# Layer 1 of a feature-cross network: six pair tiles of up to 126 rows and one leftover tile in three roles, all of them split into high and low parts

**Profiler page.** The page is one execution under the profiler, slowest core; times in us unless marked ns, Lnnn a source line. Parts: engine busy times, 40 slices in busy tenths (PEclk is TensorE's granted clock), DMA queues, the critical chain, the costliest instruction groups (busy, mean ns, idle before and its releaser), DMA issues.

```text
span 656.2 us, 11214 instructions
## 1 busy us (share of the span) xinstructions
PE 636.5 (97%) x2940; PEld 501.2 (76%) x2940; DVE 552.8 (84%) x1384; ACT 507.4 (77%) x1723; POOL 455.5 (69%) x416
## 2 busy tenths in 40 slices
PE   3989999999999999999999999999999999999998
PEld 1666757777778878788777888878777888888887
DVE  3798879799998988898899888979799898987880
ACT  1666758788888788788888878878887887878971
POOL 7775886979887786876878687777779774552320
PEclk9999999999999999999999999999999999999999
DMA  4654358231405050240504214050321405000000
GB/s 117 147 130 105 90 149 238 46 103 29 120 14 135 4 140 8 40 110 12 138 3 91 57 33 116 8 141 3 71 78 24 124 9 137 2 4 2 2 0 1
DMA packets 64909, 45.65 MB, mean 70 GB/s; under 512 B 36437, under 2 KB 47647, under 8 KB 64846
## 3 DMA queue, kind: packets, MB, share of 16 engines
q1 hardware_dynamic: 54335, 40.25, 23.1%
q0 software_dynamic: 5120, 1.32, 2.6%
q10 hardware_dynamic: 5391, 3.37, 1.8%
HBM read 38.47 MB, written 5.22 MB: 67 GB/s over the span
## 4 chain that ended last, share of the span: by engine, by line
PE 81%; DVE 9%; POOL 4%; issue 3%; ACT 2%; DMA 1%; DVEq 0%; POOLq 0%; ACTq 0%
PE ybank L555 18%; PE ybank L557 18%; PE ybank L556 18%; PE l1bank L514 7%; PE aux L603 5%; PE gbank L531 5%; DVE scaled L1040 4%; DVE added L1046 2%; PE l1bank L507 2%; PE l1bank L505 2%; PE l1bank L506 2%; ACT prod L790 1%; PE gbank L448 1%; POOL pairs L390 1%; POOL rows L379 1%
## 5 line engine op out<-in xcount | busy, mean ns | idle before, releaser
L790 ACT ACTIVATE prod<-ybank,x0pos 128x128 f32<-128x128 f32 x1536 | 416.9, 387 | 56.6 <-DVE added L1046 33.5
L555 PE MATMUL ybank<-w2h,x1h 128*128 128x512 f32 (+1 forms) x640 | 263.5, 412 | 3.9 <-DVE x1l L958 2.3
L557 PE MATMUL ybank<-w2h,x1l 128*128 128x512 f32 (+1 forms) x640 | 247.0, 386 | 0.0
L556 PE MATMUL ybank<-w2l,x1h 128*128 128x512 f32 (+1 forms) x640 | 246.7, 385 | 0.0
L1040 DVE SCALAR_TENSOR_TENSOR scaled<-ybank,x0pos,scaled 128x128 f32<-128x128 f32 x704 | 198.6, 341 | 49.5 <-PE ybank L557 49.3
L379 POOL DMA_INDIRECT rows<-in_table,ids x150 | 172.9, 1153 | 38.0 <-issue 33.4
L398 POOL TENSOR_TENSOR both<-scaled,added 128x512 f32<-128x512 f32 x63 | 81.7, 1297 | 124.3 <-DVE added L1046 124.2
L1046 DVE TENSOR_TENSOR added<-prod,added 128x512 f32<-128x512 f32 x192 | 155.5, 810 | 3.8 <-ACT prod L790 1.6
L555 PEld LDWEIGHTS ybank<-w2h,x1h 128*128 128x128 f32 x640 | 120.2, 188 | 37.2 <-DVE scaled L1040 8.1
L556 PEld LDWEIGHTS ybank<-w2l,x1h 128*128 128x128 f32 x640 | 120.3, 188 | 25.1
L557 PEld LDWEIGHTS ybank<-w2h,x1l 128*128 128x128 f32 x640 | 120.1, 188 | 23.4
(11 more groups left out here) (102 smaller groups left out, 389.2 us busy)
## 6 DMA issues: line engine op xcount, KB each, us to landing
pairs<-x0t SPq DMA_DIRECT2D x90, 234.0 KB
x0t<-x0per SPq DMA_DIRECT2D x45, 78.0 KB
factor<-x0t SPq DMA_DIRECT2D x45, 78.0 KB
gram<-in_f ACTq DMA_DIRECT2D x3, 832.0 KB, 6.1
rows<-in_table,ids POOLq DMA_INDIRECT x150
pairs<-x0t SPq DMA_DIRECT2D x15, 156.0 KB
x0diag<-x0pos SPq DMA_DIRECT2D x120, 10.0 KB
bounce<-rows SPq DMA_DIRECT2D x15, 80.0 KB, 1.6
```

What stands on the lines that cost most here:

```text
L555: nc.tensor.matmul(out, x1h[:, p, pos], high, start=True, stop=False)
L556: nc.tensor.matmul(out, x1h[:, p, pos], low, start=False, stop=False)
L557: nc.tensor.matmul(out, x1l[:, p, pos], high, start=False, stop=True).then_inc(y_ready, 1)
L790: done = nc.scalar.activation(prod[:, n % PRODS, j * M:(j + 1) * M], ybank[q % RING][:, j * M:(j + 1) * M], ACT.Copy, scale=x0pos[:, p, i, ...
```

**Starting point.**

| what | value |
|---|---|
| median of 3 runs | 657.23 us (656.9 to 658.05) |
| the profiled execution | 657.96 us, its span 656.2 us |
| TensorE busy | 636.5 us (97% of the span), 2940 matmuls |
| VectorE busy | 552.8 us (84%) |
| ScalarE busy | 507.4 us (77%) |
| GpSimd busy | 455.5 us (69%) |
| chain of waits, by engine | PE 81%, DVE 9%, POOL 4%, issue 3%, ACT 2%, DMA 1% |
| granted TensorE clock | full in all 40 slices |

**Computes.**

```
e = stack(tbl_f[ids[:, f]] for f in 0..38)            # 512 x 39 x 16
x0 = xk = e
for W in [f0, f1, f2]:                                # (39*39)x128, (128*39)x128, (128*39)x128
    z = einsum('bfd,bgd->bfgd', x0, xk)               # all pairs, position by position d
    xk = einsum('bpd,pm->bmd', z.reshape(b, f*g, d), W)
    outs.append(xk)
h = concat([sum(concat(outs, axis=1), axis=-1), dense_ctx], axis=1)
h = relu(h @ W_top1 + b_top1); h = relu(h @ W_top2 + b_top2); y = h @ W_top3
```

**Patch.** The 780 pairs are laid out anew: four tiles of 126 rows, two of 117, and 42 leftover pairs as tile 6. The shifted copies start at other rows of a period of x0, which is written four times to DRAM by one transfer in place of four; the factor comes by two transfers in place of three; the leftovers and their factor have transfers of their own, which go in three runs of rows, and from group 4 on through a small DRAM buffer. From group 4 on all tiles are split. A full tile has three fp32r products as before. The leftover tile stands three times under itself (126 rows, its roles): a table of 0 and -1 per row makes its pairs full, full and low part, and its weights high, low and full, so that one fp32r product does for three. The low part is written over the pairs. The high parts have two buffers, one per use in turn, and are made ahead of ScalarE's first and fourth product of a tile, the low parts ahead of VectorE's second and fifth step. The products with the low parts go to the end of the slot, behind the gram product. ScalarE drains layer 1 behind its gram copy. The fold works in place, so that its own buffer falls away, and VectorE's first step of a tile waits for the whole fold two tiles back in place of its first operation. Groups 0 to 3 keep fp32 products, of seven tiles with the new rows.

```diff
-NS = (F0 + 1) // 2
-SPT = 3
-NK = -(-NS // SPT)
-PAIR_ROWS = [F0 * len(range(k, NS, NK)) for k in range(NK)]
-FACTOR_START = [-NK * j % F0 for j in range(SPT)]
-PER = SPT * F0 + NK - 1
-PERIODS = -(-PER // F0)
+SHIFTS = [30, 9, 19, 20, 28, 29]
+FACTOR_START, FACTOR_STEP = 30, 3
+TAIL = 9
+ROWS = 3 * F0 + TAIL
+NK = len(SHIFTS) + 1
+REST = NK - 1
+REST_RUNS = [(9, 18, 21), (9, 28, 11), (29, 9, 10)]
+NR = sum(n for *_, n in REST_RUNS)
+ROLES = 3
+FP32_ROWS = [ROWS] * 4 + [ROWS - TAIL] * 2 + [NR]
+PAIR_ROWS = [ROWS] * 4 + [ROWS - TAIL] * 2 + [ROLES * NR]
+PERIODS = 4
+PER = PERIODS * F0
+RUNS = len(REST_RUNS)
...
-SPLIT_FROM, SPLIT = 4, [0, 2, 4, 6]
-HIGH_BEFORE, LOW_BEFORE = 0, 1
-W1_SPLIT_IN = 6
+SPLIT_FROM, FULL = 4, [0, 1, 2, 3, 4, 5]
+SPLIT = FULL + [REST]
+HIGH_BEFORE, LOW_BEFORE = (0, 3), (1, 4)
+W1_SPLIT_IN, W1_LOW_IN = 6, GT * (SPLIT_FROM - 1) - 1
...
+        with nc.sbuf_tensor("pairs", [ROWS, 2, NK, 512], fp32) as pairs:
+            pass
+        pairs_low = sb("pairs_low", [ROWS, 2, NK, 512], fp32r)
...
-                for start in range(0, PER, F0):
-                    m = min(F0, PER - start)
-                    sp.dma_start(t["x0t"][p][start:start + m, cols],
-                                 x0per[0:m, p, some, :].rearrange("p b d -> p (b d)")).then_inc(x0t_in[p], 16)
-                sp.wait_ge(x0t_in[p], from_unit1(group, 16 * PERIODS))
-                for j, start in enumerate(FACTOR_START):
-                    sp.dma_start(factor[j * F0:(j + 1) * F0, p, cols], t["x0t"][p][start:start + F0, cols]
-                                 ).then_inc(factor_in[p], 16)
-                for k in range(NK):
-                    sp.dma_start(pairs[0:PAIR_ROWS[k], p, k, cols], t["x0t"][p][k:k + PAIR_ROWS[k], cols]
...
+                x0, x0t = x0per[0:F0, p, some, :].rearrange("p b d -> p (b d)"), t["x0t"][p]
+                sp.dma_start(x0t[0:PER, cols].rearrange("(a f) n -> f a n", f=F0),
+                             x0.unsqueeze(1).broadcast_to([F0, PERIODS, n * D])).then_inc(x0t_in[p], 16)
+                sp.wait_ge(x0t_in[p], from_unit1(group, 16))
+                whole = 3 * F0
+                sp.dma_start(factor[0:whole, p, cols], bass.AP(
+                    x0t.tensor, FACTOR_START * GB * D + first * D, [[FACTOR_STEP * GB * D, 3], [GB * D, F0], [1, n * D]])
+                    ).then_inc(factor_in[p], 16)
+                sp.dma_start(factor[whole:ROWS, p, cols], x0t[F0:F0 + TAIL, cols]).then_inc(factor_in[p], 16)
+                for k, start in enumerate(SHIFTS):
+                    sp.dma_start(pairs[0:PAIR_ROWS[k], p, k, cols], x0t[start:start + PAIR_ROWS[k], cols]
                                  ).then_inc(shifted_in[p][k], 16)
+                if group < SPLIT_FROM:
+                    load_runs(group, 1, pairs[0:NR, p, REST, cols], cols, shifted_in[p][REST])
+                    return
+                for side in range(2):
+                    at = side * NR
+                    for run in REST_RUNS:
+                        a, m = run[side], run[2]
+                        sp.dma_start(t["rest"][p][at:at + m, :], x0per[a:a + m, p, :, :].rearrange("p b d -> p (b d)")
+                                     ).then_inc(rest_out[p], 16)
+                        at += m
+                sp.wait_ge(rest_out[p], ((group - SPLIT_FROM) // 2 + 1) * 16 * 2 * RUNS)
+                sp.dma_start(pairs[0:ROLES * NR, p, REST, :], rest_of(p, 1)).then_inc(shifted_in[p][REST], 16)
+            def load_runs(group, side, to, cols, done):
+                at = 0
+                for run in REST_RUNS:
+                    a, m = run[side], run[2]
+                    sp.dma_start(to[at:at + m, :], t["x0t"][group % 2][a:a + m, cols]).then_inc(done, 16)
+                    at += m
...
+            def load_rest_factor(group):
+                sp.wait_ge(*multiplied(group - 1, REST))
+                if group < SPLIT_FROM:
+                    load_runs(group, 0, rest_factor[0:NR, :], slice(0, GB * D), rest_in)
+                else:
+                    sp.dma_start(rest_factor[:], rest_of(group % 2, 0)).then_inc(rest_in, 16)
...
-                if T > 0:
-                    pool.wait_ge(x2_ready, T)
-                nc.gpsimd.tensor_tensor(both[:], scaled[:, slot, :], added[:, slot, :], ALU.add).then_inc(joined, 1)
-                pool.wait_ge(joined, T + 3)
-                nc.gpsimd.tensor_tensor(both[:, 0:256], both[:, 0:256], both[:, 256:512], ALU.add).then_inc(folded, 1)
+                nc.gpsimd.tensor_tensor(scaled[:, slot, :], scaled[:, slot, :], added[:, slot, :], ALU.add
+                                        ).then_inc(joined, 1)
+                pool.wait_ge(joined, T + 1)
+                nc.gpsimd.tensor_tensor(scaled[:, slot, 0:256], scaled[:, slot, 0:256], scaled[:, slot, 256:512], ALU.add
+                                        ).then_inc(folded, 1)
                 pool.wait_ge(folded, T + 1)
                 if T >= GT:
                     pool.wait_ge(gram_ready, T - (GT - 1))
-                nc.gpsimd.tensor_tensor(x2[:, T % GT, :], both[:, 0:128], both[:, 128:256],
+                nc.gpsimd.tensor_tensor(x2[:, T % GT, :], scaled[:, slot, 0:128], scaled[:, slot, 128:256],
                                         ALU.add).then_inc(x2_ready, 1)
...
                     if group >= SPLIT_FROM and k in SPLIT:
-                        i = SPLIT.index(k)
-                        pe.wait_ge(w1l_ready, 1)
-                        pe.wait_ge(split_low, split_index(group, k) + 1)
-                        nc.tensor.matmul(l1bank[:], w1h[0:n, i, :], split_h[0:n, :], start=(k == 0), stop=False)
-                        nc.tensor.matmul(l1bank[:], w1l[0:n, i, :], split_h[0:n, :], start=False, stop=False)
-                        last = nc.tensor.matmul(l1bank[:], w1h[0:n, i, :], split_l[0:n, :],
-                                                start=False, stop=(k == NK - 1))
-                        if k < NK - 1:
-                            last.then_inc(split_used, 1)
+                        n, i, split = PAIR_ROWS[k], SPLIT.index(k), split_index(group, k)
+                        if k < REST:
+                            pe.wait_ge(split_high, split + 1)
+                            pe.wait_ge(w1l_ready, 1)
+                            nc.tensor.matmul(l1bank[:], w1h[0:n, i, :], split_h[0:n, split % 2, :],
+                                             start=(k == 0), stop=False)
+                            nc.tensor.matmul(l1bank[:], w1l[0:n, k, :], split_h[0:n, split % 2, :],
+                                             start=False, stop=False)
                         continue
+                    n = FP32_ROWS[k]
                     pe.wait_ge(*multiplied(group, k))
                     last = nc.tensor.matmul(l1bank[:], w1[0:n, k, :], pairs[0:n, p, k, :],
                                             start=(k == 0), stop=(k == NK - 1))
-                if ks[-1] == NK - 1:
+                if ks[-1] == REST and group < SPLIT_FROM:
                     last.then_inc(l1_full, 1)
+            def layer1_low(group, ks):
+                for k in ks:
+                    if k in SPLIT:
+                        pe.wait_ge(split_low, split_index(group, k) + 1)
+                        if k == REST:
+                            pe.wait_ge(w1_rest_ready, 1)
+                        n = PAIR_ROWS[k]
+                        nc.tensor.matmul(l1bank[:], w1h[0:n, SPLIT.index(k), :], pairs_low[0:n, group % 2, k, :],
+                                         start=False, stop=(k == REST)).then_inc(l1_full if k == REST else split_used, 1)
...
+                if T in SPLIT_IN:
+                    layer1_low(*LAYER1_IN[T])
...
-                    if n == HIGH_BEFORE and T in SPLIT_IN:
-                        high(*SPLIT_IN[T])
+                    if n == HIGH_BEFORE[0] and T == W1_SPLIT_IN:
+                        nc.scalar.copy(w1h[:, 0:len(FULL), :], w1[:, FULL[0]:FULL[-1] + 1:FULL[1] - FULL[0], :]
+                                       ).then_inc(w1h_ready, 1)
+                        nc.scalar.copy(w1h[:, len(FULL), :], w1[:, REST, :]).then_inc(w1h_ready, 1)
+                    if n in HIGH_BEFORE and HIGH_BEFORE.index(n) < len(SPLIT_IN.get(T, [])):
+                        high(*SPLIT_IN[T][HIGH_BEFORE.index(n)])
...
+            def split_free(engine, group, k):
+                n = split_index(group, k) - 2
+                if n < 0:
+                    return
+                if SPLIT[n % len(SPLIT)] == REST:
+                    engine.wait_ge(split_low, n + 1)
+                else:
+                    engine.wait_ge(split_used, split_products(n))
...
-                nc.scalar.copy(split_h[0:n, :], pairs[0:n, group % 2, k, :]).then_inc(split_high, 1)
+                nc.scalar.copy(split_h[0:n, split_index(group, k) % 2, :], pairs[0:n, group % 2, k, :]).then_inc(split_high, 1)
...
+                n, split = PAIR_ROWS[k], split_index(group, k)
```

(140 more changed lines are left out.)

56 lines of the change are left out of this document (34 added, 22 removed).

**Estimate beforehand.** TensorE was taken to bound the kernel where the change acts: 657.2 - 11.6 (cheaper products) + 4 (waits) = 649.6 us. It predicted 649.5 us, between 645.0 and 656.0; faster 0.86, same 0.04, slower 0.10.

**After the run.** The kernel now needs 1.2% more time.

The changed kernel takes 666.23 us (median of 4 runs, 663.45 to 667.0), the kernel before 657.62 us (4 runs): 1.0124 times as long, 95% interval 1.0093 to 1.0156. It is slower, by some 8.6 us.

What follows compares the result with a forecast made beforehand.

Steps and rivals of the forecast that it cites:

- TensorE's saving of 0.97 us per group, 11.6 us in all: TensorE, groups 4 to 15: fp32r products cut a group's product time from 5.34 to 4.37 us, about 11.6 us in all.
- VectorE at 94% would cost 0.3 us per group, 4 us in all: Twelve split groups: with VectorE at 94%, TensorE waits for banks or low parts some 0.3 us per group, 4 us.
- a group to last 39.5 us: Group length before the change, about 39.5 us, with VectorE busy 86.8% of it; 38.5 us expected after.
- the new transfers were counted as nothing, give or take 2 us: At the start: new transfers, copies and waits cost nothing, give or take 2 us.
- The strongest rival: VectorE becomes the limit; seven low products per group wait about 0.2 us each, 17 us, giving 662.6 us; slower 0.10.

**Why the prediction was wrong.**

The forecast was 649.5 us, faster by 7.7 us; the changed kernel took 666.2 us and is slower by 8.6. The forecast's sum took 11.6 us off for TensorE's cheaper products and added 4 us for waits.

**The main cause** is that two things ate the saving and more. The change put VectorE's and ScalarE's work so close to TensorE's that TensorE waits for them in many tiles, and it loaded the factor (what the shifted copies of x0 are multiplied by) with a transfer that lands about 4.5 us late and holds the pairs' transfers back. With the factor loaded by three transfers again the kernel took 661.4 us, with three pair tiles left as fp32 products 665.1, with both 654.7 us, against 657.6 to 658.6 us for the kernel before, run beside each.

**TensorE's saving of 0.97 us per group, 11.6 us in all, was right as a mechanism.** Products of fp32r start 0.23 us apart after the change as before it. Where the other engines keep up it comes out nearly as worked out: with three tiles unsplit and the factor by three transfers again, 0.46 us per group was expected, and from one chunk to the next (16 tiles, four groups) the gram products, one per tile, lie 153.43 us apart in place of 154.96, 0.38 us per group.

**The step that failed first: VectorE at 94% would cost 0.3 us per group, 4 us in all.** The 94% itself came out (291.97 of 310 us), in part by luck: the forecast took a group to last 39.5 us, where the gram products give 38.7 (154.96 / 4), and it counted on a group shortened by the saving, which stayed as long as it was. What it costs was mis-sized: with the factor by three transfers again the kernel took 661.4 us, some 14 us more than the 658.6 us of before less the full saving of 11.6, where the forecast had 4. A mean share was read as slack. Tiles differ in TensorE's work: those whose slot holds no part of layer 3 or of the dense layers (29 to 31 below) are short, and in them VectorE's work, which varies less (8.5 to 9.6 us of busy time for one tile after the change), is the longer. The distances of successive gram products, us, from the timelines ("VectorE relieved" is the changed kernel with the factor by three transfers and with three of VectorE's products per group cut to 64 of 512 columns):

```
product of tile         28     29     30     31     32     33
before                 9.77   8.87   7.97   9.21  10.37  10.01
changed                9.61   8.35   9.48   9.25  11.24   9.45
VectorE relieved       9.61   8.44   9.02   8.82  10.84   9.38
```

Where TensorE was the longer, the change brings up to half a microsecond; at 30 and 32 it loses 1.5 and 0.9 (at 30, some 0.2 of it is one product more that TensorE has there). At 30 VectorE is busy for all of the 9.48 us, at 32 for 10.74 of 11.24. A whole chunk comes out at 154.76 us, as before (154.96). The first split groups, in the first chunk of 16 tiles, which has no layer 3 beside it, lose outright: from the gram product of tile 9 to that of tile 16 it took 62.99 us before, 68.45 us after, and 67.52 us after with the factor by three transfers; with three tiles left as fp32 products as well it took 63.23. So with the factor put right there is still nothing of the 11.6 us left, and the kernel is 2.7 us slower than before. That this is VectorE's and ScalarE's work, and no wait for data, is shown by taking work away on that kernel: three pair products per group of VectorE's cut to an eighth of their columns give 6.8 us back (654.6 us), ScalarE's roundings cut likewise 4.2 us (657.1 us). Set against the kernel before, run beside each, these are 5.8 and 3.4 us.

**The step that failed second: the new transfers were counted as nothing, give or take 2 us.** Undoing one of them alone gives 4.9 us (666.2 to 661.4). The factor's 117 rows came by one transfer with a pattern of 3 x 39 x 512 numbers. Its last parts landed 7.4 us after the issue, those of three transfers of 39 rows after 2.9 us, and the pair tiles queued behind it had three late parts each. Before the change the first pair tile of this group landed 1.9 us ahead of VectorE's first product (168.45 and 170.34 us), so a delay of some 4 us could turn into a wait. VectorE waited 5.6 us in seven waits, 4.4 of them at the second group and at the first split group, and the start came later: the gram product of tile 8 came 3.4 us later than before, with the factor by three transfers 0.7 us. Of these 3.4 us some 1.4 are the profiled execution's own: TensorE had waited 2.24 and 0.62 us for VectorE's pairs there, its granted clock was then 0.5 (the level of 1.2 GHz) from 56.6 to 60.0 us, and two fp32 products took 3.36 us from start to next start. In the run of the changed kernel with ScalarE's roundings cut and nothing else, where the factor is as late but the clock stayed full, they took 1.91, and tile 8's gram product came 2.0 us late. The Trainium skill, "DMA: Bandwidth & Descriptors", section "Why a DMA increments its semaphore by 16 and not by 1", says that a transfer is split over the largest number of engines up to 16 that divides the slowest dimension of both its patterns, source and destination; for 3 that gives three engines, for 39 thirteen and for 126 fourteen. The trace agrees: twelve data updates for the factor's two transfers (three, and nine for the 9 rows), thirteen for each transfer of 39 rows, and fourteen for a pair tile of 126, three of them late.

**The two hide each other.** With three tiles left as fp32 products, so that VectorE's load was nearer that of before (busy 141.0 us in 16 tiles; 136.6 before, 146.3 in the changed kernel), but the factor late, only 1.1 us were gained (665.1 us): TensorE had 0.51 us more per group to do, and VectorE's wait for the pairs grew from 5.6 to 13.4 us. The transfer costs 4.9 us where VectorE is full (666.2 to 661.4) and 10.4 us where it is not (665.1 to 654.7).

**The strongest rival had the right direction.** It had VectorE as the limit, with 17 us of waits of the low products at the slot's end, and 662.6 us. That this is close to the 661.4 us with the factor by three transfers is luck, for it put the wait in the wrong place: low products waited for VectorE some 2.6 us in all in the shown waits of the changed kernel, the ring's banks, which VectorE had not yet scaled, 5.6 us. The rest shows as no wait of TensorE's; that it is spread over starts that come a little late is not shown singly.

**Right or harmless were** the one periodic copy (four copies take 665.7 us, the same, though this was tried with the factor still late) and the leftovers' transfers, which have the same pattern as the factor's, 3 outermost (split in three, with the factor by three transfers too, 661.4 us, the same as without).

**What to carry to other kernels.**

When the bounding engine is relieved by moving work to one that is already 87% busy, compare the two tile by tile, not by their mean share: here 16 tiles took 154.8 us, although TensorE's products would have taken an estimated 151.1 (154.96 less four times 0.97) and VectorE was busy for 146.3. Look at the outermost dimension of every transfer's pattern, and put a long one there; here a transfer with 3 outermost landed late and delayed parts of the six transfers queued behind it. When undoing one suspected cause changes little, undo it again on top of another before it is cleared.

**What the runs showed of the hardware.**

A 117-row load into SBUF, with the 9-row load issued behind it, took 7.4 us from issue to its last part with 3 x 39 rows in its pattern, and with 39 rows outermost, in three transfers, 2.9 us; over all whole groups it was 6.4 to 7.4 and 2.9 to 3.6 us. Not only were its own parts late: the six pair transfers issued next on the same queue each had three parts 1.5 to 2.3 us behind the last of the others. With VectorE at 94% of busy time, three narrower products per group, out of some 36.5 us of its work per group (145.9 us in 16 tiles), changed the kernel's time by 1.0% (661.4 to 654.6 us; 0.9% when each is set against the kernel before run beside it). The subtractions of the low parts, with a median of 0.68 us, took up to 1.75 us, 0.85 in the mean; what stretches some of them no run here shows.
